# Base product of the first group of chunks in the form of the last group's, the next x loaded block by block, and a reordered beginning

## The chip, the cores and the metric

One core of a Trainium2 chip runs the whole kernel. The metric is the device time of one execution in microseconds (us), the median of several. TensorE (PE) multiplies, VectorE (DVE) and ScalarE (ACT) work elementwise, GpSimd (POOL) and SyncE (SP) mostly issue DMAs.

## The reference

```python
gate = x @ W_gate.T + lora(x); up = x @ W_up.T + lora(x)
act  = silu(gate) * up
y    = act @ W_down.T + lora(act)               # lora chosen per sequence
w2   = softmax(top_2(y @ gate_w.T))             # 8 experts, rank 16
out  = x + y @ base_w.T + base_b + 2 * sum_e w2[e] * (y @ lora_A[e].T) @ lora_B[e].T
```

x is 2048 rows of 1024 (8 sequences of 256), F is 2752, all in fp32. Each fp32 operand is split in a high part (rounded to fp32r) and a low part (the rest), and each product of two tiles is three matmuls: high by high, high by low, low by high.

## The kernel before

The rows are four chunks of 512. Two chunks make a group (`SUPERS` = 2 groups, `s` = 0 and 1). In a group, gate/up and down are computed for both chunks at once by a scheme with seven products of half-size blocks in place of eight (`A11, A12, S2, S1, S3, S4, A22`, with sums S of weight blocks and sums T of x blocks).

Weights stream in order of operations n. SP loads a slab into `raw` (4 places), ACT writes the high part of half a slab into one of `NS` = 6 places of `w` (`hi(n)`), DVE the low part (`lo(n)`), PE multiplies (`ready(n)` waits for `slab_ready`) and frees the place (`slab_used`). ACT and DVE therefore run up to five operations ahead of PE. One operation is 12 matmuls of 512 columns for a half slab in the down and base stages (24 where a whole output tile takes its two halves). The order of all other work of ACT, DVE, POOL and SP is written out by hand between the `hi` and `lo` of the operations; each engine takes its list in order.

Stages of a group: remainder and adapter products of x (`remainder(kk)`, `adapters(kk)`, 80 matmuls), the first gate/up pair, 20 further pairs, the down stage (positions `p` 0 to 77), and the base stage with router, experts and output.

**The beginning** (s = 0): x is loaded in 16 tiles, blocks B11, B12, B21, B22 for kk = 0 to 3. `x_sums_first(kk)` on DVE makes the four sums T1, T3, T2, T4 of each kk; `x_sum` (ACT, high) and `x_sum_whole` (DVE, low) split them. The first pair is special (`very_first_pair`): 96 plain matmuls with `t_lora(0)`, `t_lora(1)` and lora products between. `r_high`/`r_low` turn a `t_lora` result into `r_mv`; PE waits for `r_ready` 1 before `t_lora(1)` and for `r_ready` 2 before the last of its four operations. The second pair (i = 1) is in the seven-product form: A11, A12, then S2, for which PE waits on `copied` (ACT has copied A11's result from the bank, L783) and which ACT reaches only after `hi(16)`, the weight sum S4 that DVE makes in `calc_s4` (L1249).

**The base stage of the first group before** goes chunk by chunk (t = 0, 1): 8 steps of logits and low-rank products (40 matmuls), 8 output tiles of 24 matmuls (`base(m)`), 8 expert products of 3 (`experts(m)`). DVE adds bias, bank and the x tile that POOL loaded into one of three places (`evacuate`, L1484); POOL stores. Between them ACT and DVE split the x of the next group (B11, B12, B21, B22, T1).

**The base stage of the last group** does both chunks at once: 80 matmuls of logits and low rank, then seven products of 4 operations of 12 matmuls in the order `B_ORDER` (A11, S2, S1, S3, S4, A22, A12), 16 expert products after them; results are copied out and added on the way (`base_add`, L1400) and finished in `base_out` (L1405). `b` counts its operations 0 to 29: 2 of logits, then 28.

Of the kernel before, what the change touches and what calls it, by code (L numbers as in the profile page):

```python
# [5 lines left out]
P = 128  # L6
# [17 lines left out]
O_B = (O_D + 78, O_D + 78 + 2 * (KT + 1))  # L24
OPS = O_B[1] + 2 * (KT + 1)
# [17 lines left out]
U_B = (U_P1 + 14, U_P1 + 14 + KT + 1)  # L43
UNITS = U_B[1] + KT + 1
# [6 lines left out]
N_OPS = LAST * OPS + O_B[0] + 2 + 7 * HALF  # L51
U_BA, U_BB = (U_B[0] + 1, U_B[0] + 3, U_B[0] + 4, U_B[0] + 6), (U_B[0] + 2, U_B[0] + 5)
U_B4, U_B22, U_B12 = U_B[0] + 7, U_B[0] + 9, U_B[0] + 11
U_BEND = U_B[0] + 13
# [5 lines left out]
W_BASE_K = W_BASE + KT  # L60
# [20 lines left out]
RES = 3  # L81
WARM = 12
# [40 lines left out]
def base_at(o):  # L123
    q, kk = divmod(o - O_B[0] - 2, HALF)
    return B_ORDER[q], kk


def base_op(j, kk):
    return O_B[0] + 2 + HALF * B_ORDER.index(j) + kk


def unit_loads(u):
    v = u % UNITS
    if u // UNITS == LAST and v >= U_B[0]:
        return 1 if v == U_B[0] or v in U_BA else 2
    return 4 if v == U_AGU else 2 if v in (U_ADN, U_ADN + 1) or U_P1 <= v < U_B[0] else 1
# [6 lines left out]
def unit_last_op(u):  # L143
# [9 lines left out]
    elif v < U_B[0]:  # L153
        ph = [j for j in WITH_STD if U_STD[j] == v]
        o = std_op(ph[0], 1) if ph else max(down_op(A22, fp) for fp in range(PAIRS) if down_unit(A22, fp) == v)
    elif v < U_B[1]:
        o = O_B[0] + 2 * (v - U_B[0]) + 1
    else:
        o = O_B[1] + 2 * (v - U_B[1]) + 1
# [3 lines left out]
def build(nc, w_stream, a_gu, a_dn, b_gu, b_dn, lora_b, to_split, kept, x_t, idx, out):  # L163
# [5 lines left out]
    with ctx:  # L169
# [63 lines left out]
        res = (X[0], X[1], Z)  # L233
        s_sb, a_sb = Y[0], Y[1]
# [16 lines left out]
        ps_low, ps_gl, ps_lg, ps_wt = bank[1], bank[7], bank[4], bank[5]  # L251
        ps_lg8 = bank[1]
        ps_lows, ps_gls, ps_wts = (bank[1], bank[7]), (bank[4], bank[5]), (bank[4], bank[5])
        ps_out = [bank[0], bank[6], bank[2], bank[3], bank[1], bank[7], bank[0], bank[6]]
# [8 lines left out]
        t1_full = [sem(f"t_full_t1{kk}") for kk in range(HK)]  # L263
        t_full = {g: sem(f"t_full_{T_NAME[g]}") for g in (T2, T3, T4)}
# [22 lines left out]
        down_done, dn_hi, dn_ready = sem("down_done"), sem("dn_hi"), sem("dn_ready")  # L287
# [3 lines left out]
        out_done, out_evac = sem("out_done"), sem("out_evac")  # L291
        res_full = [sem(f"res_full{i}") for i in range(RES)]
        stored = [sem(f"stored{i}") for i in range(RES)]
        stored_last = sem("stored_last")

        bo_hi = {B12: xp_hi[B12], B21: xp_hi[B21], B22: xp_hi[B22], T1: t_hi[T1], T2: t_hi[T2], 7: t_hi[T3], T4: t_hi[T4]}
# [19 lines left out]
        def dn(t, half, k):  # L316
            return xr[:, (5 if t else 3) + k // HK, half, k % HK]
# [463 lines left out]
        def _(ae):  # L781
# [188 lines left out]
            for s in range(SUPERS):  # L970
# [136 lines left out]
                if s == LAST:  # L1107
                    break
# [1220 lines left out]
```

## Time and profile before

| | us |
|---|---|
| median of 3 runs | 1598.25 (1597.79 to 1599.18) |
| the profiled execution | 1598.88 |
| its span, first to last instruction | 1597.1 |
| PE busy | 1586.0 (99%), 6980 matmuls |
| DVE, ACT, POOL busy | 1074.7, 691.8, 143.6 |
| mean granted TensorE clock | 0.998 |

The execution's own time is 1.8 us over its span, which lies around the instructions. A PE that is busy is not a PE that starts a matmul as often as it can: ends are modelled, so what a piece of work took is read from the start of one piece to the start of the next.

### The profile page before, as it was taken

The page shows a single profiled execution, that of the slowest core. Times are in us where ns is not written, and L with a number is a line of the kernel's source. Part 1 is how long each engine was busy: PE and PEld are TensorE (multiplying, and loading weights), DVE is VectorE, ACT ScalarE, POOL GpSimd, SP SyncE. Part 2 cuts the span into 40 slices and gives each one's busy share as a digit, 9 for nine tenths or more (in the row PEclk, how much of TensorE's full clock was granted, in tenths as well). Part 3 has the DMA queues.
Part 4 walks back from the last instruction along what each step waited for, and adds up shares of the span by engine and source line. Part 5 has one row for each costly group of instructions (what it writes and reads, how often), then busy time and mean ns, then how long its engine had stood idle before and what let it go on. Part 6 is the DMA issues. An engine that isn't in the chain of part 4 may idle for free.

```text
span 1597.1 us, 19841 instructions
## 1 busy us (share of the span) xinstructions
PE 1586.0 (99%) x6980; PEld 1293.4 (81%) x6980; DVE 1074.7 (67%) x1751; ACT 691.8 (43%) x1226; POOL 143.6 (9%) x241
## 2 busy tenths in 40 slices
PE   8999999999999999999999999999999999999998
PEld 6888888888888888877887888888888888888787
DVE  7866666666668985554649666666666687557773
ACT  6444434443445454342435343443444454454440
POOL 0000000000000232001100000000000000000012
PEclk9999999999999999999999999999999999999999
DMA  6333333333367655445543333333333664334242
GB/s 207 105 111 107 112 112 112 113 111 104 102 218 231 217 178 192 158 160 182 193 158 106 111 106 104 108 113 112 113 112 112 230 206 139 99 119 157 87 132 106
DMA packets 93045, 221.76 MB, mean 139 GB/s; under 512 B 12626, under 2 KB 14802, under 8 KB 92946
## 3 DMA queue, kind: packets, MB, share of 16 engines
q1 hardware_dynamic: 75426, 163.07, 32.0%
q0 software_dynamic: 17520, 57.42, 9.7%
q8 instruction: 56, 0.92, 0.2%
q14 instruction: 43, 0.35, 0.1%
HBM read 171.16 MB, written 49.28 MB: 138 GB/s over the span
## 4 chain that ended last, share of the span: by engine, by line
PE 98%; DVE 1%; DMA 0%; issue 0%; ACT 0%; SPq 0%; POOLq 0%; POOL 0%; DVEq 0%
PE bank L1869 98%; DVE xr L1206 0%; DMA raw<-in_w_stream 0%; DVE w L1206 0%; PE bank L2143 0%; PE bank L2228 0%; DVE b_st L1289 0%; ACT w L783 0%; PE bank L2233 0%; PE bank L2149 0%; SPq L521 0%; DVE x_tile L1405 0%; DVE x_tile L1268 0%; DVE x_tile L1266 0%; DVE phl L1206 0%
## 5 line engine op out<-in xcount | busy, mean ns | idle before, releaser
L1869 PE MATMUL bank<-xr,w 128*128 128x512 f32 x6180 | 1447.1, 390 | 4.0 <-DVE xr L1206 2.0
L1869 PEld LDWEIGHTS bank<-xr,w 128*128 128x128 f32 x6180 | 1160.5, 188 | 253.4 <-issue 2.4
L1206 DVE TENSOR_TENSOR w<-raw,w 128x512 fp32r<-128x512 f32 (+1 forms) x245 | 165.9, 680 | 159.9 <-ACT w L783 159.4
L1206 DVE TENSOR_TENSOR w<-s_tmp,w 128x512 fp32r<-128x512 f32 x170 | 116.6, 688 | 190.4 <-ACT w L783 190.4
L783 ACT ACTIVATE w<-raw 128x512 fp32r<-128x512 f32 (+1 forms) x245 | 151.5, 621 | 208.5 <-PE bank L1869 199.9
L783 ACT ACTIVATE ev<-bank 128x512 f32<-128x512 f32 x139 | 82.0, 596 | 245.4 <-PE bank L1869 245.4
L783 ACT ACTIVATE w<-s_tmp 128x512 fp32r<-128x512 f32 x170 | 106.1, 626 | 127.7 <-PE bank L1869 64.7
L1206 DVE TENSOR_TENSOR xr<-x_tile,xr 128x512 fp32r<-128x512 f32 (+1 forms) x214 | 154.0, 737 | 1.3 <-ACT xr L783 1.2
L783 ACT ACTIVATE xr<-x_tile 128x512 fp32r<-128x512 f32 x220 | 131.3, 617 | 6.1 <-DVE x_tile L1266 2.2
L1206 DVE TENSOR_TENSOR w<-x_tile,w 128x512 fp32r<-128x512 f32 x100 | 74.6, 746 | 77.0 <-ACT w L783 76.1
L783 ACT ACTIVATE w<-x_tile 128x512 fp32r<-128x512 f32 x100 | 63.2, 632 | 140.8 <-PE bank L1869 140.8
L1869 PE MATMUL bank<-r_mv,b_st 128*128 128x512 f32 x208 | 68.9, 390 | 0.0
L1044 ACT ACTIVATE ev<-ev 128x512 f32<-128x512 f32 x40 | 25.3, 632 | 82.9 <-DVE ev L1539 82.9
L1206 DVE TENSOR_TENSOR stage<-ev,stage 128x512 fp32r<-128x512 f32 x84 | 57.2, 685 | 0.0
L783 ACT ACTIVATE stage<-ev 128x512 fp32r<-128x512 f32 x84 | 52.6, 628 | 4.8 <-DVE ev L1469 2.7
L1533 DVE TENSOR_TENSOR ev<-ev,bank 128x512 f32<-128x512 f32 x41 | 28.2, 687 | 28.2 <-PE bank L1869 28.1
L1869 PEld LDWEIGHTS bank<-r_mv,b_st 128*128 128x128 f32 x208 | 39.0, 188 | 8.5 <-DVE r_mv L1450 0.5
L1869 PE MATMUL bank<-stage,adn 128*64 128x512 f32 x168 | 45.4, 392 | 0.0
L701 POOL DMA_DIRECT2D op_d<-ev x20 | 11.0, 549 | 332.6 <-DVE ev L1469 206.0
L714 POOL DMA_DIRECT2D op_d<-t_tmp x60 | 32.4, 540 | 85.5 <-DVE t_tmp L1314 71.0
L783 ACT ACTIVATE b_st<-b_raw 128x512 fp32r<-128x512 f32 (+1 forms) x50 | 33.5, 674 | 4.5 <-DMA b_raw<-in_b_dn 4.5
L709 POOL DMA_DIRECT2D op_d<-ev x20 | 10.8, 540 | 265.1 <-DVE ev L1469 251.2
(177 smaller groups left out, 966.5 us busy)
## 6 DMA issues: line engine op xcount, KB each, us to landing
raw<-in_w_stream SPq DMA_DIRECT2D x109, 512.0 KB, 4.0
x_tile<-op_d SPq DMA_DIRECT2D x140, 256.0 KB, 2.7
op_d<-t_tmp POOLq DMA_DIRECT2D x80, 256.0 KB, 3.0
raw<-in_w_stream SPq DMA_DIRECT2D x72, 256.0 KB, 3.6
op_d<-ev POOLq DMA_DIRECT2D x60, 256.0 KB, 2.3
x_tile<-in_w_stream SPq DMA_DIRECT2D x60, 256.0 KB, 4.1
b_raw<-in_b_gu SPq DMA_DIRECT2D x88, 128.0 KB, 2.6
x_tile<-in_x_t SPq DMA_DIRECT2D x24, 256.0 KB, 6.3
```

What stands on the lines that cost most here:

```text
L701: pool.dma_start(op_d[s, fp, A11], X[0]).then_inc(op_stored[A11], 16)
L709: pool.dma_start(op_d[s, fp, A12], X[1]).then_inc(op_stored[A12], 16)
L714: pool.dma_start(op_d[s, fp, ph], t_tmp[:, k - 1]).then_inc(op_stored[ph], 16)
L783: return ae.activation(dst, src, ACT.Copy)
L1044: ae.activation(Y[i % 2], Y[i % 2], ACT.Silu).then_inc(silu_done, 1)
L1206: return ve.tensor_tensor(dst, src, high.bitcast(fp32), ALU.subtract)
L1533: ve.tensor_tensor(Y[i % 2], Y[i % 2], ps_e[:], ALU.add).then_inc(summed, 1)
L1869: return pe.matmul(ps, left, right, start=start, stop=stop, skip_group_check=True)
```

## The change

The first group's base stage now has the last group's form: the function `base(s)` on PE, ACT and DVE, `base_loads(s)` on SP and `base_results(s)` on POOL run for both groups, and the chunk-by-chunk form is gone. `x_next` on ACT and DVE places the splitting of the next x between its operations, each block after the product whose place it takes: B22 after S2, B21 after S1, T4 after S3, B11 after S4, B12 after A22; SP loads them in that order (`x_after`). T1 is split in the transition, where T4 was. POOL loads the x to be added into one set of four places, one after the other. PE starts the second group with `adapters(0)` and `adapters(1)`, and `remainder(0)` after the last output has left its bank. In both groups the high and low parts of B11 for the base stage move from p = 36 to p = 62.

The beginning: the remainder slab is loaded in two halves, the first one ahead of all x; ACT and DVE split it ahead of x; 8 warm-up matmuls instead of 12; the four `x_sums_first` are each done later, and the splitting of T2, T1 and T4 is moved into `very_first_pair`.

```diff
 RING = 6
-RES = 3
-WARM = 12
+WARM = 8
...
+            def x_after(s, j, b):
+                sp.wait_ge(slab_used, s * OPS + base_op(j, HALF - 1) + 1)
+                for kk in range(HK):
+                    x_plain(s + 1, b, kk)
...
             sp.dma_start(ids[:], idx).then_inc(idx_full, 16)
+            sp.dma_start(raw[:, U_REM, 0:HK * P], w_stream[W_REM, :, 0:HK * P]).then_inc(rem_first, 16)
             x_plains(0, 0, (B11, B12))
-            unit(0, U_REM, w_stream[W_REM])
+            sp.dma_start(raw[:, U_REM, HK * P:], w_stream[W_REM, :, HK * P:]).then_inc(raw_full[U_REM], 16)
...
-                    gate_up(s + 1, 0)
+                sp.wait_ge(slab_used, s * OPS + O_B + 2)
+                for kk in range(HK):
+                    x_plain(s + 1, B12, kk)
+                x_after(s, S2, B22)
+                base_loads_last(s)
+                x_after(s, S1, B21)
+                sp.wait_ge(b_sum, 4 * HALF * s + HALF)
+                x_sum(T1)
+                which[s + 1] = adapters(s + 1)
+                unit(s + 1, U_REM, w_stream[W_REM])
+                sp.wait_ge(slab_used, s * OPS + base_op(S3, HALF - 1) + 1)
+                x_sum(T4)
+                agu_unit(s + 1, which[s + 1])
+                x_after(s, S4, B11)
+                b_group(s + 1, 0, which[s + 1])
+                gate_up(s + 1, 0)
             sp.wait_ge(out_evac, CHUNKS * KT)
             sp.dma_start(out[2 * LAST, HALF - 1], C11_OUT[HALF - 1]).then_inc(stored_last, 16)
...
@@ -894,8 +869,8 @@
             ae.wait_ge(zeroed, 1)
             warm_silu()
+            hi(0)
             x_plains(0, 0, (B11, B12))
-            hi(0)
...
+                for kk in range(HK):
+                    x_sum(0, T2, kk)
                 r_high(0, 1)
                 hi(O_GU + 7)
+                for kk in range(HK):
+                    x_sum(0, T1, kk)
+                hi(O_GU + 8)
                 ae.wait_ge(slab_used, FIRST_LAST)
-                for kk in range(HK):
-                    x_sum(0, T3, kk)
+                for g in (T3, T4):
+                    for kk in range(HK):
+                        x_sum(0, g, kk)
                 ae.wait_ge(g1_done, 1)
                 ae.activation(X[0], ps_a[0][:], ACT.Silu).then_inc(copied, 3)
                 ae.wait_ge(g2_done, 1)
                 ae.activation(Y[0], ps_d[:], ACT.Silu).then_inc(silu_done, 2)
-                for j in range(8, 12):
+                for j in range(9, 12):
...
+            def x_next(s, b):
+                if 13 <= b < 17:
+                    x_plain(s + 1, B22, b - 13)
+                if 18 <= b < 22:
+                    x_plain(s + 1, B21, b - 18)
+                if 22 <= b < 26:
+                    x_sum(s + 1, T4, b - 22)
+                if 24 <= b < 28:
+                    x_plain(s + 1, B11, b - 24)
+                if 26 <= b < 30:
+                    if b == 26:
+                        ae.wait_ge(slab_used, s * OPS + base_op(A22, HALF - 1) + 1)
+                    x_plain(s + 1, B12, b - 26)
...
             x_plains(0, 0, (B21, B22))
-            x_sums_first(0)
             x_plains(0, 1)
             lo(2)
             lo(3)
-            x_sums_first(1)
+            x_sums_first(0)
             x_plains(0, 2)
-            x_sums_first(2)
             lo(4)
             x_plains(0, 3)
-            x_sums_first(3)
             ve.wait_ge(const_hi, 1)
             low_part(gw[:, :, EXPERTS:], eight(to_split_sb[:, C_GATE:C_GATE + KT * EXPERTS], EXPERTS), gw[:, :, 0:EXPERTS])\
                 .then_inc(const_ready, 1)
             lo(5)
-            x_sum_whole(T2)
+            x_sums_first(1)
             p_low(0, 0)
             p_low(0, 1)
...
+            def x_next(s, b):
+                if 14 <= b < 18:
+                    x_plain(s + 1, B22, b - 14)
+                if 19 <= b < 23:
+                    x_plain(s + 1, B21, b - 19)
+                if 23 <= b < 27:
+                    x_sum(s + 1, T4, b - 23)
+                if 25 <= b < 29:
+                    x_plain(s + 1, B11, b - 25)
+                if 27 <= b < 30:
+                    x_plain(s + 1, B12, b - 27)
+                    if b == 29:
+                        x_plain(s + 1, B12, HK - 1)
...
             def very_first_pair():
                 r_low(0, 0)
+                x_sums_first(3)
+                r_low(0, 1)
                 calc_s1(0, 1)
                 calc_s2(0, 1)
-                r_low(0, 1)
                 lo(O_GU + 7)
+                x_sum_whole(T2)
+                lo(O_GU + 8)
+                x_sum_whole(T1)
                 calc_s3(0, 1)
+                lo(O_GU + 9)
                 x_sum_whole(T3)
+                lo(O_GU + 10)
+                lo(O_GU + 11)
                 for kk in range(HK):
...
+                                ve.wait_ge(tmp_stored, 64 * HK)
                             ve.wait_ge(slab_used, at0 + std_op(A22, 1) + 1)
...
                             last.then_inc(slab_used, 1)
+                if s > 0:
+                    pe.wait_ge(out_evac, 2 * s * KT - HALF)
+                    adapters(0)
+                    adapters(1)
+                    pe.wait_ge(out_evac, 2 * s * KT)
                 remainder(0)
                 remainder(1)
-                if s > 0:
-                    pe.wait_ge(out_evac, 2 * s * KT)
-                adapters(0)
-                adapters(1)
+                if s == 0:
+                    adapters(0)
+                    adapters(1)
                 for kk in range(2, HK):
...
                 pe.wait_ge(d_sum, 16 * (s + 1))
-                if s == LAST:
-                    break
-                for t in range(2):
-                    c = 2 * s + t
-                    o = at0 + O_B[t]
-                    if t == 1:
-                        pe.wait_ge(out_evac, c * KT - 2)
-                    pe.wait_ge(const_ready, 1)
...
+                base(s)
```

On PE, in the first group's base stage right after the logits (`xr` holds the rows, `w` the weights, `route` the router's small products, `phl` and `low_t` the experts' input). Before, for one chunk:

```order
L1869 MATMUL bank<-xr,w 128x512 x27
L2143 MATMUL bank<-kept_sb,route 128x8 x4
L1869 MATMUL bank<-xr,w 128x512 x48
L2149 MATMUL bank<-kept_sb,route 128x128 x4
L1869 MATMUL bank<-xr,w 128x512 x24
L1869 MATMUL bank<-phl,b_st 128x512 x2
L1869 MATMUL bank<-phl,r_mv 128x512
```

Now, for both chunks:

```order
L1766 MATMUL bank<-xr,w 128x512 x15
L1866 MATMUL bank<-kept_sb,route 128x8 x4
L1866 MATMUL bank<-kept_sb,route_97 128x8 x4
L1766 MATMUL bank<-xr,w 128x512 x60
L1871 MATMUL bank<-kept_sb,route 128x128 x4
L1766 MATMUL bank<-xr,w 128x512 x12
L1871 MATMUL bank<-kept_sb,route_97 128x128 x4
L1766 MATMUL bank<-xr,w 128x512 x147
L1766 MATMUL bank<-low_t_95,b_st 128x512 x2
L1766 MATMUL bank<-low_t_95,r_mv 128x512
```

The 2 x 8 x 24 = 384 base matmuls became 7 x 4 x 12 = 336; logits, experts and router keep their number. With the four warm-ups PE's list is 6928 matmuls and transposes long instead of 6980.

On DVE, in the beginning, from the low parts of the operations after the first `b_st` to the sum S4 (the last row). Before:

```order
L1206 TENSOR_TENSOR xr<-x_tile_59,xr 128x2048
L1450 SCALAR_TENSOR_TENSOR r_mv<-r_mv,kept_sb,bank 64x256 x4
L1231 TENSOR_TENSOR s_tmp<-raw 128x512
L1237 TENSOR_TENSOR s_tmp<-s_tmp,raw 128x512
L1450 SCALAR_TENSOR_TENSOR r_mv<-r_mv,kept_sb,bank 64x256 x4
L1206 TENSOR_TENSOR w<-raw,w 128x512
L1242 TENSOR_TENSOR s_tmp<-raw 128x512
L1206 TENSOR_TENSOR xr<-t_raw,xr 128x2048
L1206 TENSOR_TENSOR xr<-x_tile_61,xr 128x512 x4
L1206 TENSOR_TENSOR w<-raw,w 128x512
L1206 TENSOR_TENSOR w<-s_tmp,w 128x512 x3
L1249 TENSOR_TENSOR s_tmp<-raw,s_tmp 128x512
```

Now, first the part up to the second `r_mv` (`x_tile_62` is x of kk = 3):

```order
L1393 SCALAR_TENSOR_TENSOR r_mv<-r_mv,kept_sb,bank 64x256 x4
L1210 TENSOR_TENSOR x_tile_59<-x_tile_62 128x512
L1211 TENSOR_TENSOR t_raw<-x_tile_62 128x512
L1213 TENSOR_TENSOR x_tile_63<-x_tile_62,x_tile_59 128x512
L1215 TENSOR_TENSOR x_tile_61<-x_tile_62,x_tile_63 128x512
L1393 SCALAR_TENSOR_TENSOR r_mv<-r_mv,kept_sb,bank 64x256 x4
```

and then, down to S4:

```order
L1178 TENSOR_TENSOR s_tmp<-raw 128x512
L1184 TENSOR_TENSOR s_tmp<-s_tmp,raw 128x512
L1154 TENSOR_TENSOR w<-raw,w 128x512
L1154 TENSOR_TENSOR xr<-x_tile_63,xr 128x2048
L1154 TENSOR_TENSOR w<-raw,w 128x512
L1154 TENSOR_TENSOR xr<-x_tile_59,xr 128x2048
L1189 TENSOR_TENSOR s_tmp<-raw 128x512
L1154 TENSOR_TENSOR w<-s_tmp,w 128x512
L1154 TENSOR_TENSOR xr<-t_raw,xr 128x2048
L1154 TENSOR_TENSOR w<-s_tmp,w 128x512 x2
L1154 TENSOR_TENSOR xr<-x_tile_61,xr 128x512 x4
L1196 TENSOR_TENSOR s_tmp<-raw,s_tmp 128x512
```

The sums of kk = 3 stand between the two `r_mv`, and the splits of T2 and T1 (the two 128x2048 on `x_tile_63` and `x_tile_59`) and both first weight sums stand behind the second `r_mv`, ahead of S4.

On DVE, in the last product (A12) of the first group's base stage (`x_tile_61`: T4, `x_tile_51`: B11, `x_tile_53`: B12; the `kept_sb` rows are outputs; before, the names are `x_tile_59` for T1 and `ev` for an output). At the end of the second chunk before:

```order
L1206 TENSOR_TENSOR xr<-x_tile_59,xr 128x512
L1484 SCALAR_TENSOR_TENSOR ev<-bank,kept_sb,ev 128x512
L1206 TENSOR_TENSOR w<-raw,w 128x512
L1206 TENSOR_TENSOR w<-raw,w 128x8x32 x2
L1484 SCALAR_TENSOR_TENSOR ev<-bank,kept_sb,ev 128x512
```

Now:

```order
L1154 TENSOR_TENSOR w<-raw,w 128x512
L1154 TENSOR_TENSOR xr<-x_tile_61,xr 128x512
L1154 TENSOR_TENSOR xr<-x_tile_51,xr 128x512
L1352 SCALAR_TENSOR_TENSOR x_tmp<-bank,kept_sb,x_tmp 128x512 x4
L1154 TENSOR_TENSOR w<-raw,w 128x8x32 x2
L1154 TENSOR_TENSOR xr<-x_tile_51,xr 128x512
L1154 TENSOR_TENSOR xr<-x_tile_53,xr 128x512
```

Four outputs leave in one piece here, behind one low part of weights and two of x; before, single outputs alternated with low parts.

## Rows read from the trace of the kernel before

**Rows 1.** The page: TensorE's busy time, and the chain that ended last, by engine

```profile
PE 1586.0 (99%) x6980; PEld 1293.4 (81%) x6980; DVE 1074.7 (67%) x1751; ACT 691.8 (43%) x1226; POOL 143.6 (9%) x241
...
PE 98%; DVE 1%; DMA 0%; issue 0%; ACT 0%; SPq 0%; POOLq 0%; POOL 0%; DVEq 0%
```

**Rows 2.** The chain in order of time, first group's base stage: start, us, what

```profile
705.01 11.11 PE bank L1869 x48
...
716.55 47.40 PE bank L1869 x208
...
764.93 11.11 PE bank L1869 x48
```

**Rows 3.** Timeline, last group's base stage, without a wait: start, us, engine, instruction

```profile
1539.64 18.52 PE L1869 MATMUL bank<-xr,w 128*128 128x512 f32 x81
```

**Rows 4.** Stretches of 2 us, PE: length, busy (count), granted clock, DMA share, GB/s

```profile
14.00:16.00 2.00, 1.59 (x5) 0.70 1.03 323
16.00:18.00 2.00, 2.00 (x6) 0.50 0.99 365
18.00:20.00 2.00, 2.00 (x10) 0.95 1.05 404
```

**Rows 5.** Timeline of the beginning, with the idle time before a piece and its releaser

```profile
2.60 5.49 PE L1869 MATMUL bank<-r_mv 128*128 128x512 f32 x12 [2.60 <-POOL r_mv L751]
...
3.86 0.63 ACT L783 ACTIVATE xr<-x_tmp 128x512 fp32r<-128x512 f32 x1 [1.08 <-DMA x_tmp<-in_x_t]
...
7.96 1.15 ACT L783 ACTIVATE w<-raw 128x512 fp32r<-128x512 f32 x2 [2.57 <-DMA raw<-in_w_stream]
...
11.04 0.68 DVE L1263 TENSOR_TENSOR x_tile<-x_tmp 128x512 f32<-128x512 f32 x1
...
13.28 1.34 ACT L783 ACTIVATE w<-raw 128x256 fp32r<-128x256 f32 x4 [0.72 <-DMA raw<-in_a_gu]
13.58 2.49 DVE L1206 TENSOR_TENSOR xr<-x_tile,xr 128x512 fp32r<-128x512 f32 x4
...
14.41 22.72 PE L1869 MATMUL bank<-xr,w 128*128 128x512 f32 x92 [2.02 <-DVE xr L1206]
...
25.06 0.42 ACT L783 ACTIVATE cgu<-to_split_sb 128x256 fp32r<-128x256 f32 x1 [2.39 <-DMA kept_sb<-in_kept]
```

**Rows 6.** Timeline, first and second pair of the first group

```profile
41.23 1.96 DVE L1450 SCALAR_TENSOR_TENSOR r_mv<-r_mv,kept_sb,bank 64x256 fp32r<-64x256 f32 x4
...
44.48 1.55 ACT L783 ACTIVATE r_mv<-bank 64x256 fp32r<-64x256 f32 x4 [4.81 <-PE bank L1869]
...
49.92 2.20 ACT L783 ACTIVATE xr<-t_raw 128x512 fp32r<-128x512 f32 x4 [3.23 <-PE bank L1869]
...
52.21 2.29 DVE L1206 TENSOR_TENSOR xr<-t_raw,xr 128x2048 fp32r<-128x2048 f32 x1 [2.85 <-issue]
...
54.42 2.49 DVE L1206 TENSOR_TENSOR xr<-x_tile,xr 128x512 fp32r<-128x512 f32 x4
...
56.98 8.32 PE L1869 MATMUL bank<-xr,w 128*128 128x512 f32 x36
...
59.24 0.68 DVE L1249 TENSOR_TENSOR s_tmp<-raw,s_tmp 128x512 f32<-128x512 f32 x1
...
60.55 0.58 ACT L783 ACTIVATE ev<-bank 128x512 f32<-128x512 f32 x1
...
68.09 0.57 ACT L783 ACTIVATE ev<-bank 128x512 f32<-128x512 f32 x1
...
69.00 5.62 PE L1869 MATMUL bank<-xr,w 128*128 128x512 f32 x24
```

**Rows 7.** Groups of instructions in the transition, 832 to 850 us, PE: idle time, releasers

```profile
L1869 PE MATMUL bank<-xr,w 128*128 128x512 f32 x63 | 15.4, 393 | 0.7 <-ACT ev L783 0.4 <-issue 0.2
```

**Rows 8.** Timeline, last group's base stage: outputs on DVE; and the page's x loads on SP

```profile
1563.55 2.72 DVE L1405 SCALAR_TENSOR_TENSOR x_tile<-bank,kept_sb,x_tile 128x512 f32<-128x512 f32 x4
...
x_tile<-in_x_t SPq DMA_DIRECT2D x24, 256.0 KB, 6.3
```

More of the change, by code:

```diff
@@ L1047, in _ @@
                 d0 = at0 + O_D
-                for p in range(O_B[0] - O_D):
+                for p in range(O_B - O_D):
                     hi(d0 + p + LEAD)
@@ L1572, in very_first_pair @@
                 for kk in range(HK):
                     x_sum(0, T4, kk)
-                for j in range(8, 12):
-                    lo(O_GU + j)
                 calc_s4(0, 1)
@@ L1669, in _ @@
                 d0 = at0 + O_D
-                for p in range(O_B[0] - O_D):
+                for p in range(O_B - O_D):
                     if p == 0:
@@ L1925, in adapters @@
                         ready(n)
+                        for g in ((B11, B21), (B12, B22))[t]:
+                            pe.wait_ge(x_ready[g], 2 * HK * s + kk + 1)
                         both = w[:, n % NS].rearrange("p a n -> p (a n)")
@@ L2161, in _ @@
-            o, c = LAST * OPS + O_B[0], 2 * LAST
-            def logits_and_low(t, g, k):
-                n = o + k // HK
-                for half in range(2):
-                    mm(ps_gls[t][0:2 * EXPERTS, :], gw[:, k], bo(g, half, k % HK), start=k + half == 0, stop=k == KT - 1 and half == 1)
-                return three(ps_lows[t][:], op_tile(n, 0, k % HK), op_tile(n, 1, k % HK), bo(g, 0, k % HK), bo(g, 1, k % HK), k == 0, k == KT - 1)
-            def experts8(ps, t, m):
-                cols = slice(m * P, (m + 1) * P)
-                return three(ps[:], b_st[:, cols], lora_lo[:, cols], low_hl[t][:, 0], low_hl[t][:, 1], m >= HALF and t == 1, True)
@@ L2173, in _ @@
-            pe.wait_ge(const_ready, 1)
-            ready(o)
-            for kk in range(HK):
-                pe.wait_ge(dn_ready, c * KT + kk + 1)
-                logits_and_low(0, B11, kk)
-                pe.wait_ge(bo_ready[B12], SUPERS * HK + kk + 1)
-                last = logits_and_low(1, B12, kk)
-            last.then_inc(slab_used, 1)
-            ready(o + 1)
-            for t, g in ((1, B22), (0, B21)):
-                for kk in range(HK):
-                    pe.wait_ge(bo_ready[g], SUPERS * HK + kk + 1)
-                    last = logits_and_low(t, g, HK + kk)
@@ L2242 @@
+                base(s)
 _OUT = (CHUNKS, KT, P, TOK)
```

855 lines of the change are left out of this document (341 added, 514 removed).

## The prediction

> **What bounds the kernel now.** I read first the page's busy times and its chain: TensorE is busy for 1586.0 of 1597.1 us, and 98% of the chain is TensorE [rows 1]. So a change gains by fewer matmuls or fewer waits of TensorE, and work added to VectorE or ScalarE costs only where TensorE comes to wait for it. Next, what a matmul costs: not its 390 ns of modelled duration, but the distance of starts. In the last group's base stage 81 matmuls in a row take 18.52 us [rows 3]; the last one starts 0.39 before the end, so the distance is (18.52 - 0.39) / 80 = 0.2266 us. Then the granted clock: it is full everywhere but in the beginning and at the very end. After TensorE had stood idle for 2.02 us ahead of 14.41 [rows 5] the clock was at 0.5, the lower level (1.2 GHz), through 16 to 18 us, and the shares of the stretches around (0.70, 0.95) put its fall at 14.8 and its return at 18.2: 3.4 us at half, 1.7 us of work lost [rows 4]. Last, the timeline of the beginning and of the two places where the new order puts work ahead of something that TensorE waits for.
>
> **The change part by part, against the profiled execution (1598.88 us, span 1597.1).**
>
> *Fewer matmuls in the first group's base stage.* 384 base matmuls become 336; logits, experts and router stay. 48 x 0.2266 = **-10.9 us**. In the old form each run of 48 matmuls between the router's steps took 11.11 us [rows 2], where 48 distances are 10.88, so there were small waits of 0.2 us twice (the run of 208, 47.40, has only 0.3 more than its 47.13). The last group's form does the same without a wait [rows 3]: **-0.4 us**.
>
> The Trainium skill (TensorE: Matmul & The Clock Gate, section Back-to-back issue gap) gives two other prices for 512 columns: about 131 ns sustained and 216 ns isolated. The saving would be 6.3 or 10.4 us by these; the row's 226.6 ns is for this very mix of weight loads and fp32r matmuls and decides.
>
> *The next x inside the base stage.* ScalarE gets 20 high parts and VectorE 20 low parts, at 0.61 us each (four in 2.49 [rows 6] with 0.08 overlap) 12 us, from operation 13 of 30 on, against 16 operations of 2.72 us and the expert products, 54 us. I walked VectorE through the last group's rows with these added: it reaches every `lo` in time, since that is due five operations (13.6 us) ahead of TensorE. The one place without such a lead is A12. There TensorE wants the four outputs of C21 gone after two operations, 24 x 0.2266 = 5.4 us after it starts A12. VectorE can start its `lo` only 0.7 us in (ScalarE's high part comes first), then has three low parts (1.8) and four outputs (2.72 for four [rows 8]): 5.3 us, and what a semaphore takes comes on top. **+0.3 us**, between 0 and, if a load of B11 is late as well, some 3 (a rival below). The outputs of C22, 4.9 us of VectorE work later, have 8.1 us. C11's outputs leave under the 16 matmuls of `adapters(0)` and `adapters(1)` (3.6 us), which is what their move is worth. The loads: B22, B21, T4 and B11 are issued 2 to 4 operations (5.4 to 11 us) before ScalarE takes them; an x load lands 6.3 us after its issue in the median [rows 8], and ScalarE itself is five operations ahead. The adapter's and gate's slabs are behind the B11 loads in SP's queue, and have 10 us or more.
>
> *The transition.* TensorE waits here for 0.7 us before its `xr` products [rows 7], at the tail of one chain: free places, then 8 splits of sums, then `phl`. T1 replaces T4 among the eight, T4's load is gone from this place; the new wait for the stores of the outputs ends long before. 0, at most 0.5 either way.
>
> *p = 62 for B11.* 4 x 0.61 us on each of ScalarE and VectorE while both have about a third free; 0. The added wait of VectorE at p = 76 for POOL's stores is over some 50 us before: 0.
>
> *The beginning.* First what TensorE would gain. Before, 104 matmuls are done at 37.13, 12 ahead of the idle time and 92 in the piece [rows 5]. Counted back, 37.13 - 104 x 0.2266 = 13.56: TensorE is as late as if it had started then and never waited. Now the first half slab is first in the queue and lands like the first x tile, at 3.86; the real products can begin at 2.60 + 8 x 0.4575 = 6.3, when the warm-ups (12 in 5.49) end. They then trickle, since x lands no faster than before. The low parts of kk = 1 no longer stand behind the four sums of kk = 0 (11.04 to 13.58, 2.54 us). The next to be late are the adapters' weights: they landed at 13.28, one more DMA issue ahead of them makes that 13.7, and with a high and a low part (0.7 and 0.7) the 25th matmul can start at 15.1; counted back, 9.7, and the x of kk = 2, behind the sums of kk = 0, makes it 9.9. TensorE would be 3.7 us ahead.
>
> But what is late next is VectorE's list. Its anchor is a load that does not move: ScalarE gets `kept` at 25.06 [rows 5] because the bytes ahead of it are the same; `gw` follows on VectorE at 26.0. From there: gw and lo(5) 0.9, four sums 2.53, two `phl` 1.2, lo(6) 0.6, two `b_st` 1.35, lo(7) 0.6, four sums 2.53: 35.7. `r_mv` 2.0 (its input is there at 36.0): 38.0. Sums of kk = 3, 2.53: 40.5. Now ScalarE must split T2 (2.20) before its second `r_mv` (1.55) [rows 6]: 44.3. VectorE's `r_mv`: 46.3. TensorE wants that at 9.9 + 160 x 0.2266 = 46.1, so nothing is lost yet. Then VectorE has, up to S4, two weight sums 1.3, five low parts 3.0, three whole splits at 2.21 (52.21 to 54.42) 6.6, one sum 0.6, the four of T4 2.4, S4 0.6: 14.6, which gives 60.9; ScalarE's high part and copy (1.2) end at **62.1**. TensorE wants to start S2 of the second pair at 9.9 + 216 x 0.2266 = 58.9. It waits 3.2 us; before, that product started at 56.98 + 24 x 0.2266 = 62.42, with the copy done at 61.13 and no wait [rows 6]. Of 3.7 us 0.3 is left.
>
> And the tail of this chain comes later than before: S4 ends at 60.9 against 59.92, and all that ScalarE and VectorE do behind it, down to the copy at 68.09, hangs on it. This copy then ends at 69.7, and the product S3 that needs it, which started at 69.00, starts then: 0.7 later than before. Besides, TensorE's 3 us of idling is more than the 2.02 us after which the clock was at half. If it falls again for 3.4 us, the 28 matmuls between end at 62.1 + 6.3 + 1.7 = 70.1, 1.1 later than before, and more if part of the slow stretch lies behind them. I take **+1.0 us**; ends: -3.7 (nothing of the chain binds) and +2.5.
>
> The Trainium skill (TensorE: Matmul & The Clock Gate, section HAM oscillation) says that a TensorE which waits for data between bursts is throttled again; the rows at 14 to 18 us agree. By this rule the slow piece comes in each longer wait.
>
> **Sum:** -10.9 - 0.4 + 0.3 + 0 + 1.0 = -10.0 us. The span would be 1587.1, the profiled execution 1588.9, and against the median of 1598.25 (0.6 below the profiled one) **1588.3**.
>
> **The rivals.**
>
> (a) The beginning keeps its gain: VectorE's list is faster than I count, or less of it is in front of S4. -10.9 - 0.1 - 3.7 gives 1583.6. For it: the order there was written for an earlier TensorE. Against: the 14.6 us of work behind the second `r_mv` is a count of instructions. 1 in 10.
>
> (b) The first group's base stage waits in A12: outputs of C21 behind low parts of x, and these behind a late load of B11, which is issued only when S4 is done, 5.4 us before ScalarE takes it, while a load takes 6.3 us. With a wait of 3.5 us there: 1591.8. 3 in 20.
>
> (c) A second slow clock: the waits at 59 us and in the transition each bring one, or the trickling start does (then the chain of `r_mv` starts later as well and all behind it shifts). 1.7 to 3.4 us more: 1590.0 to 1591.7. 1 in 10.
>
> (d) Slower than before. SP takes its list in order and now waits in it for S2, S1, S3 and S4 to end. If x blocks land L us after ScalarE should take them, ScalarE's high parts behind them wait, and TensorE after 13.6 us of lead. The change is slower from L = 13.6 + 10.0 = 23.6 us on; with 30 it is 16.4 us later, 1604.7. The median load of 6.3 us is far below. 1 in 50. That the change doesn't do what it says is excluded by the lists of instructions: 52 matmuls fewer.
>
> **How the numbers follow.** The forecast (1586 to 1590) has 63 in 100, (a) 10, (b) 15, (c) 10, (d) 2. The range from 1585.2 to 1591.8 takes in the forecast, most of (b) and (c), and part of the way to (a). Within 0.2% (3.2 us, about what a measurement of this kernel can tell from no change) lies only an accumulation of (b), (c) and a bad beginning: 3 in 100; slower 2; faster 95.
>
> **What would show it.** In the profile of after: 6928 instructions on TensorE; a base stage of the first group 11 us shorter, without waits but a few tenths in A12; in the beginning a real matmul at about 6.3 us, and a wait of about 3 us around 59 to 62 us, ended by ScalarE's copy `ev<-bank` after VectorE's S4; perhaps the clock at 0.5 behind it. No such wait, or S2 of the second pair well before 62 us, would make the beginning's term wrong; a wait of over 1 us between the logits and the adapters of the second group, the base stage's.

## Result: 7.7 us faster, and the profile after

| | before | after |
|---|---|---|
| median, 6 runs each | 1599.22 us (1597.79 to 1600.02) | 1591.57 us (1590.54 to 1593.02) |
| profiled execution, its span | 1598.88, 1597.1 us | 1590.54, 1588.8 us |
| TensorE matmuls | 6980 | 6928 |

The ratio is 0.9953, 95% interval 0.9943 to 0.9964. The forecast was 1588.3 us (range 1585.2 to 1591.8): the time is 3.3 us above it, just inside the range and outside the 1586 to 1590 us that the prediction held most likely.

The page after has the lines that answer to [rows 1]: TensorE is as full as before, with 52 matmuls less.

```profile
PE 1574.7 (99%) x6928; PEld 1282.3 (81%) x6928; DVE 1105.3 (70%) x1797; ACT 701.6 (44%) x1247; POOL 144.2 (9%) x241
...
PE 94%; ACT 1%; DVE 1%; DMA 1%; issue 1%; SPq 0%; POOLq 0%; POOL 0%; ACTq 0%; DVEq 0%
```

The chain of the changed kernel in order of time (start, us, what) answers to [rows 2]. It runs through the first group's base stage, the transition, and the last group's base stage.

```profile
69.94 641.77 PE bank L1766 x2825
711.70 1.88 PE bank L1866 x16
713.58 13.83 PE bank L1766 x60
...
731.06 86.18 PE bank L1766 x380
...
818.58 5.37 DMA x_tile<-t_d
```

```profile
837.73 657.95 PE bank L1766 x2896
1495.68 1.88 PE bank L1866 x16
1497.55 15.43 PE bank L1766 x60
```

The same places in the chain of the kernel before:

```profile
847.57 657.88 PE bank L1869 x2896
1505.45 1.88 PE bank L2228 x16
1507.33 13.83 PE bank L1869 x60
```

Two things are to be seen. TensorE starts the long piece of 2896 matmuls at 837.73 us; before, the same piece started at 847.57. Up to here 9.8 us are won. Then the last group's base stage, whose code is the same in both kernels, takes 15.43 us for the piece of 60 matmuls behind the router's short ones (L1866), and the first group takes 13.83 for the same piece. Before, the last group took 13.83 as well. So 1.6 us were lost where nothing was changed. The stretches of TensorE there (length, busy and count, granted clock, DMA share, GB/s) show why:

```profile
1497.00:1498.00 1.00, 1.00 (x7) 0.91 0.00 0
1498.00:1499.00 1.00, 1.00 (x4) 0.50 0.00 0
1499.00:1501.00 2.00, 2.00 (x6) 0.50 0.84 250
1501.00:1502.00 1.00, 1.00 (x5) 0.88 0.85 242
```

TensorE did not wait. It ran at the lower level (1.2 GHz) for 3.4 us, right behind the row of 16 short matmuls.

The beginning, timeline of the changed kernel (start, us, engine, instruction, idle time before it and its releaser), answers to [rows 5, 6]:

```profile
6.18 0.89 PE L1766 MATMUL bank<-xr,w 128*128 128x512 f32 x3
...
14.69 18.65 PE L1766 MATMUL bank<-xr,w 128*128 128x512 f32 x80 [1.05 <-DVE w L1154]
33.17 1.07 PE L1766 MATMUL bank<-phl,cgu 128*128 128x512 f32 x4
...
60.44 0.68 DVE L1196 TENSOR_TENSOR s_tmp<-raw,s_tmp 128x512 f32<-128x512 f32 x1
...
61.75 0.58 ACT L762 ACTIVATE ev<-bank 128x512 f32<-128x512 f32 x1
...
62.38 3.02 PE L1766 MATMUL bank<-xr,w 128*128 128x512 f32 x12 [2.95 <-ACT ev L762]
...
69.94 5.30 PE L1766 MATMUL bank<-xr,w 128*128 128x512 f32 x22 [0.64 <-ACT ev L762]
```

In the kernel before, the same product of `phl` started later:

```profile
36.97 1.07 PE L1869 MATMUL bank<-phl,cgu 128*128 128x512 f32 x4
```

TensorE starts its real work at 6.18 us and is 3.8 us ahead at 33.17. It gives the lead back in a wait of 2.95 us and some shorter ones, and starts the product S3 of the second pair at 69.94, 0.94 us later than before.

### The profile page after: what moved, and what is told of

Its sections match the earlier page's. It is cut to its first block, busy times and chain, and to the rows that moved or that the text cites. A ratio compares the mean times of both kernels' runs of the same rounds, so it can differ in the third digit from the quotient of the medians.

```text
span 1588.8 us, 19853 instructions
## 1 busy us (share of the span) xinstructions
PE 1574.7 (99%) x6928; PEld 1282.3 (81%) x6928; DVE 1105.3 (70%) x1797; ACT 701.6 (44%) x1247; POOL 144.2 (9%) x241
## 4 chain that ended last, share of the span: by engine, by line
PE 94%; ACT 1%; DVE 1%; DMA 1%; issue 1%; SPq 0%; POOLq 0%; POOL 0%; ACTq 0%; DVEq 0%
PE bank L1766 94%; ACT xr L762 1%; DMA x_tile<-t_d 0%; DVE xr L1154 0%; DMA raw<-in_w_stream 0%; PE bank L1866 0%; DVE r_mv L1393 0%; ACT r_mv L762 0%; DVE w L1154 0%; PE bank L1871 0%; ACT w L762 0%; SPq L536 0%; ACT phl L762 0%; ACT ev L762 0%; DVE x_tile L1352 0%
## 5 line engine op out<-in xcount | busy, mean ns | idle before, releaser
L1766 PEld LDWEIGHTS bank<-xr,w 128*128 128x128 f32 x6116 | 1147.9, 188 | 255.3 <-ACT ev L762 6.3
L1154 DVE TENSOR_TENSOR w<-s_tmp,w 128x512 fp32r<-128x512 f32 x176 | 120.9, 688 | 197.4 <-ACT w L762 197.4
L1154 DVE TENSOR_TENSOR w<-raw,w 128x512 fp32r<-128x512 f32 (+1 forms) x223 | 150.5, 678 | 99.3 <-ACT w L762 98.8
L762 ACT ACTIVATE w<-raw 128x512 fp32r<-128x512 f32 (+1 forms) x223 | 137.6, 620 | 167.8 <-PE bank L1766 156.8
L762 ACT ACTIVATE w<-s_tmp 128x512 fp32r<-128x512 f32 x176 | 109.8, 626 | 135.1 <-PE bank L1766 68.1
L1154 DVE TENSOR_TENSOR xr<-x_tile,xr 128x512 fp32r<-128x512 f32 (+1 forms) x230 | 163.1, 727 | 2.0 <-ACT xr L762 1.9
L762 ACT ACTIVATE xr<-x_tile 128x512 fp32r<-128x512 f32 x236 | 140.6, 618 | 11.5 <-DVE x_tile L1213 4.7
L691 POOL DMA_DIRECT2D op_d<-ev x20 | 11.0, 551 | 334.1 <-DVE ev L1412 247.5
L711 POOL DMA_DIRECT2D x_tile<-in_x_t x8 | 4.3, 550 | 356.7 <-PE bank L1766 356.7
```

The source lines that it names most:

```text
L691: pool.dma_start(op_d[s, fp, A11], X[0]).then_inc(op_stored[A11], 16)
L711: pool.dma_start(C11_X[n], x_t[c, n]).then_inc(bx_full[0], 16)
L762: return ae.activation(dst, src, ACT.Copy)
L1154: return ve.tensor_tensor(dst, src, high.bitcast(fp32), ALU.subtract)
L1766: return pe.matmul(ps, left, right, start=start, stop=stop, skip_group_check=True)
```

## Experiments

Each kernel was timed in 5 rounds beside the kernel before, on one chip per batch. Single executions of one kernel spread by 1 to 4.5 us, so the medians tell apart about 1 us. For what is smaller the profiles are compared stage by stage.

**The changed kernel once more.** No edit.

> The changed kernel once more, unedited. Theory: the 1.6 us that its last group's piece of 60 matmuls took too long (15.43 against 13.83 us) is a stretch of TensorE's clock at the lower level, which falls in some executions and not in others and not always there. This profile should show the piece of 60 at 13.83 us unless the granted clock is 0.5 in it, and slow stretches of 3.4 us elsewhere; median 1591.5, single times 1590 to 1593.5. Rival: the changed kernel waits there for something each time; then the piece takes 15.4 us again with the clock at full. In the beginning both expect the wait of 2.9 us ended by ScalarE's copy at about 62.4 us and the one of 0.6 us at 69.9 us.

Measured: 1591.71 us (1588.75 to 1593.24), ratio 0.9953 (0.9939 to 0.9966). Its chain:

```profile
714.17 13.83 PE bank L1766 x60
...
1497.37 13.83 PE bank L1766 x60
```

The piece of 60 has 13.83 us in both groups: nothing waits there by design. This execution had its slow stretch elsewhere, behind the wait at 59 to 62 us:

```profile
60.00:62.00 2.00, 0.00 (x0) 1.00 0.00 0
62.00:64.00 2.00, 1.53 (x4) 0.57 0.00 0
64.00:66.00 2.00, 2.00 (x7) 0.58 0.93 168
```

S3 of the second pair then starts at 70.70 us, 0.8 later than in the first profile.

**The two halves of the change.** old_begin is the changed kernel with the old order of the beginning:

```diff
-WARM = 8
+WARM = 12
-            sp.dma_start(raw[:, U_REM, 0:HK * P], w_stream[W_REM, :, 0:HK * P]).then_inc(rem_first, 16)
             x_plains(0, 0, (B11, B12))
-            sp.dma_start(raw[:, U_REM, HK * P:], w_stream[W_REM, :, HK * P:]).then_inc(raw_full[U_REM], 16)
+            unit(0, U_REM, w_stream[W_REM])
...
+            for g in (T2, T1, T4):
+                for kk in range(HK):
+                    x_sum(0, g, kk)
             p_high(0, 0)
```

The splits and sums of ScalarE and VectorE up to the second pair follow the old lists throughout (shown for one place). begin_only is the kernel before with the same edits the other way round.

> The changed base stage with the old beginning (12 warm-ups, first slab in one load behind the first x tiles, the old order of splits and sums up to the second pair). Theory (the terms of the sum): -10.9 for 48 matmuls, -0.4 and +0.3 for waits, nothing for the transition: about 11 us below the kernel before, 1588.3, and 1 us or more below the changed kernel, since the beginning costs. The product S3 of the second pair starts at 69.0 us. Rival: the beginning costs nothing or gains (its wait of 2.9 us hides a gain that this run would show as lost): at or above the changed kernel, 1591 to 1592.

> The kernel before with the new beginning alone; its base stages are the old ones. Theory: +0.9 us by TensorE's start of S3 of the second pair at 69.94 against 69.00 us, so 1600.1 against 1599.2, within the noise of the comparison; waits of 2.9 us at 62.4 and 0.6 us at 69.9 us, ended by ScalarE's copy. If the clock falls behind the wait in most executions: 1601 to 1602. Rival: the gain of 3.7 us at the start stays: 1595.5.

Measured: old_begin 1589.50 us, ratio 0.9936 (0.9923 to 0.9950), 2.1 us below the changed kernel. begin_only 1602.01 us, ratio 1.0018 (1.0009 to 1.0027), which is 1.4 to 4.3 us above the kernel before. So all of the gain is the base stage's, and the new beginning costs, more than the 0.94 us of the two first profiles. The chain of old_begin has the slow piece in both groups:

```profile
711.88 15.43 PE bank L1761 x60
...
1496.90 15.44 PE bank L1761 x60
```

**S4 ahead of T4's low parts.**

```diff
                 lo(O_GU + 11)
+                calc_s4(0, 1)
                 for kk in range(HK):
                     x_sum(0, T4, kk)
-                calc_s4(0, 1)
```

> The changed kernel, but VectorE takes the sum S4 of the second pair ahead of the four low parts of T4 (one line moved). Theory: TensorE's wait of 2.95 us at 59.4 us hangs on VectorE's list: S4 at 60.44 holds ScalarE's high part and behind it the copy. 2.4 us earlier (four low parts) it releases TensorE at about 60.0, a wait of 0.5 us is left, and the second wait, whose chain runs on from there, shrinks too: S3 of the second pair starts 2.4 us earlier, at 67.5, and the median falls by 2.4 us to about 1589.1, below both kernels. Rival 1: T4's low parts, now the later ones, are what TensorE waits for next, and 1 us or less is gained. Rival 2: the wait is for another thing that ended at the same time, and nothing is gained.

Measured: 1592.33 us (1589.64 to 1593.62), no gain. The wait of 2.95 us shrank to 0.53, as expected, but three others took its place, as the expectation's first rival had it (timeline, TensorE):

```profile
59.88 3.01 PE L1766 MATMUL bank<-xr,w 128*128 128x512 f32 x12 [0.53 <-ACT ev L762]
63.66 0.50 PE L1766 MATMUL bank<-r_mv,b_st 128*128 128x512 f32 x1 [0.77 <-DVE b_st L1236]
...
67.98 1.10 PE L1766 MATMUL bank<-stage,adn 128*64 128x512 f32 x4 [1.04 <-issue]
69.80 2.56 PE L1766 MATMUL bank<-xr,w 128*128 128x512 f32 x10 [0.71 <-ACT ev L762]
```

The chain of waits of this kernel, from 57 us to S3, shows what they hang on:

```profile
57.93 0.69 DVE s_tmp L1196
58.62 2.41 DVE xr L1154 x4
...
61.06 0.69 DVE ev L1602
61.75 0.60 DVE ev L1603
62.34 0.61 DVE w L1154
...
62.97 4.54 DMA raw<-in_w_stream
...
69.27 0.49 ACT ev L762
```

VectorE's list as a whole binds: only when its low part at 62.34 frees the place in `raw` can the next slab be loaded (4.54 us), and ScalarE has that slab's high part ahead of the copy that S3 needs. S4 and T4's four low parts stand ahead of that low part in either order, so changing their order moved S3 by 0.14 us only.

**The router's short products.** router_split gives them in two rows of 8 matmuls, router_double does them twice in one row of 32.

```diff
-                        if j == A11 and kk == 0:
+                        if j == A11 and kk < 2:
...
-                            for a in range(8):
+                            for a in range(4 * kk, 4 * kk + 4):
...
-                            last.then_inc(lg_done, 1)
+                            if kk == 1:
+                                last.then_inc(lg_done, 1)
```

```diff
-                            for a in range(8):
+                            for a in tuple(range(8)) * 2:
```

> The changed kernel with the eight short router products of each group (8 columns each, 16 matmuls in one row, 1.88 us) given in two halves of four, the second half one operation (2.7 us) later. Theory: the drop of TensorE's clock that follows the row of 16 (seen in the last group or in both in four of five profiles of kernels that have it; never after the old form's rows of 8) comes from the row of 16 and goes: both groups' pieces behind the router run at full clock, 60 matmuls' worth in 13.8 us, and the median falls by 1.6 us for each drop that is gone, some 2 us, to 1589.5. VectorE's routing starts 2.7 us later, which is less than the 4.5 us or so it had in hand before the next step of the router. Rival: the drops come whatever the row is (the piece takes 15.4 us again at a clock of 0.5), median 1591.6. Second rival: the later routing is waited for, 1 to 3 us more.

> The changed kernel with the eight short router products of each group done twice (the second time over the same places), 32 short matmuls in one row instead of 16. Theory (the row of short matmuls makes the clock fall): besides 2 x 1.9 us for the matmuls themselves, the drop now comes in each execution and in both groups: 2 x 1.6 us against about half as many now; 3.8 + 1.5 = 5.3 us above the changed kernel, 1597, and the profile has two stretches of 3.4 us at 0.5 that begin at or just behind the rows. Rival (the drops have nothing to do with the row): + 3.8 us alone, 1595.4, with drops in one group, both or none as before.

Measured: router_split 1591.08 us (1589.13 to 1591.79). Its chain in the last group, and the clock there:

```profile
1497.51 0.98 PE bank L1866 x8
1498.50 2.94 PE bank L1766 x12
1501.44 0.98 PE bank L1866 x8
1502.42 11.11 PE bank L1766 x48
```

```profile
1499.00:1501.00 2.00, 2.00 (x10) 1.00 0.01 2
1501.00:1503.00 2.00, 2.00 (x13) 1.00 0.93 263
```

No slow stretch in either group, and the later routing is not waited for. The two rows cost a little: 0.98 + 2.94 + 0.98 + 11.11 = 16.01 us against 1.88 + 13.83 = 15.71. That is 0.3 us in each group, which the expectation had left out. The median fell by only 0.5 us where 2 were expected. Three pairs of kernels differ by this edit alone: router_split and the changed kernel (-0.5 us), both and r_first (-1.5), old_split and old_begin (-0.8), the last two below. Each of these differences is near what the medians can tell, so the price of a drop is taken from the traces. router_double took 1598.03 us at the median, but in two clusters: three of 11 executions at 1594.0 and eight from 1597.7 to 1600.3. The profiled one was of the lower cluster, with a slow piece (15.44 us) in the first group and none in the last. So a drop in each execution, which was expected, did not come. The upper cluster (mean granted clock mostly 0.994 or 0.995, against 0.996 to 0.999 for the changed kernel) lost more than one drop per row can explain; its profile wasn't taken.

**The second r_mv first.** ScalarE and VectorE each get one reordering:

```diff
                 r_high(0, 0)
+                r_high(0, 1)
                 for kk in range(HK):
                     x_sum(0, T2, kk)
-                r_high(0, 1)
...
                 x_sums_first(3)
-                r_low(0, 1)
                 calc_s1(0, 1)
                 calc_s2(0, 1)
+                r_low(0, 1)
```

> The changed kernel; in the beginning ScalarE takes its part of the second r_mv ahead of the four high parts of T2, and VectorE the two weight sums S1 and S2 ahead of its part of it. Theory: what binds up to 70 us is VectorE's list as a whole behind the idle time of 3.89 us in which it waits for ScalarE's r_mv (40.5 to 44.4 us). ScalarE now has r_mv at 42.2 instead of 44.4, VectorE fills 1.3 us of its idle time with the sums, and everything behind comes about 2.8 us earlier: S4 at 57.6, TensorE's wait at 59.4 us falls from 2.95 to 0.5 us at most, the product S3 of the second pair starts at 67.1 instead of 69.94 us, and the median falls by 2.8 us (2 to 3.5) to 1588.8. Rival: another chain (loads, ScalarE's splits of T2, which come later) takes over and 1 us or less is gained.

> The changed kernel with both edits, r_first and router_split. Theory: the two gains are at different places and add up: -2.8 and some -2 us, median 1586.8, below every kernel so far; no wait of 2.9 us in the beginning, so no drop of the clock behind it either. Rival: the gain of the one is lost at the other or at the transition: 1588.8 or above.

Measured: r_first 1590.80 us (1590.27 to 1593.12), both 1589.26 (1588.29 to 1590.35), ratio 0.9938 (0.9925 to 0.9952). Expected were 1588.8 and 1586.8. TensorE's wait was still there, 3.02 us in r_first and 3.01 in both, and S3 started at 70.96 and 69.93 us; the expectation for r_first had 67.1. The theory was half right: VectorE's first idle time went, and a new one came (timeline of r_first, VectorE and ScalarE):

```profile
51.41 0.69 DVE L1189 TENSOR_TENSOR s_tmp<-raw 128x512 f32<-128x512 f32 x1
54.20 0.69 DVE L1154 TENSOR_TENSOR w<-s_tmp,w 128x512 fp32r<-128x512 f32 x1 [2.10 <-ACT w L762]
```

```profile
52.56 0.60 ACT L936 ACTIVATE ev<-bank 128x512 f32<-128x512 f32 x1
53.06 0.59 ACT L938 ACTIVATE ev<-bank 128x512 f32<-128x512 f32 x1
53.54 1.67 ACT L762 ACTIVATE w<-s_tmp 128x512 fp32r<-128x512 f32 x3
```

The next low part needs ScalarE's high part. That stands behind the splits of T1, T3 and T4 and two SiLU (L936, L938), and ScalarE works through these without a gap from 45.66 us on; no wait for TensorE stands among them. VectorE's time won ahead of that point is spent waiting at it.

**The base stage by itself, without slow clocks.** before_split is the kernel before with the router's row of 16 (last group) in two rows; old_split is old_begin with router_split's edit.

> The kernel before, with the eight short router products of the last group given in two rows of 8 matmuls instead of one of 16 (the only such row it has). Theory: the drop of the clock behind that row comes in a part of its executions (the kernel before spreads from 1597.2 to 1601.3 us) and goes with the row: the median falls by some 0.8 us, half of 1.6, to 1598.4, and the highest single time by more, with no stretch at 0.5 in the last group's base stage. Rival: the drops have nothing to do with the row, 1599.2.

> The changed base stage with the old beginning, and the router's products in two rows of 8: the edit of the base stage by itself, with no clock drop behind the router in either group. Against before_split it leaves the terms of the sum alone: -10.9 for 48 matmuls, -0.4 and +0.3 for waits. Theory: 11.0 us below before_split, 1587.4, and 2 us below old_begin (1589.5), whose profile had two drops of 1.6 us. Rival: the step of the base stage is worth less than counted (9.7 us, as old_begin against the kernel before had it): 1588.7.

Measured: before_split 1598.91 us beside 1598.55 for the kernel before, ratio 1.0000 (0.9991 to 1.0009): 0.8 us can't be told in this interval, and 0.3 of it is paid for the second row. Inconclusive. old_split 1588.68 us, 10.2 below before_split, between the 11.0 of the theory and the 9.7 of the rival. Stage by stage (table in the next section) the base stage gave 10.9 us, which is 48 x 0.2266, as both kernels pay for two short rows there; the transition took 1.1 back.

**Both, and VectorE's order.**

```diff
+                x_sum_whole(T3)
                 lo(O_GU + 9)
-                x_sum_whole(T3)
                 lo(O_GU + 10)
                 lo(O_GU + 11)
+                calc_s4(0, 1)
                 for kk in range(HK):
                     x_sum(0, T4, kk)
-                calc_s4(0, 1)
```

> The kernel with both edits (second r_mv first, router in two rows), and in VectorE's list of the second pair T3's low part ahead of the low part of operation 9, and S4 ahead of T4's four. Theory: with r_mv early, VectorE idles 2.10 us at 51.2 to 53.3 us for ScalarE's high part of operation 9, which stands behind two SiLU; T3's 2.2 us of work fills that. S4 is then at about 56.6 us and TensorE's wait of 3 us at 59 us is gone (under 0.3); VectorE's list down to the copy ahead of S3 ends 2.1 us earlier, S3 of the second pair starts at 67.8 instead of 69.9 us. Median 2.1 us below both's 1589.3: 1587.2. Rival 1: as with s4_early the work moved behind S4 is waited for further down and under 1 us is gained. Rival 2: nothing is gained before the clock stays full there.

Measured: **1587.00 us** (1586.57 to 1587.34), ratio 0.9923 (0.9909 to 0.9936), where 1587.2 was expected; the fastest of all, 4.6 us below the changed kernel. VectorE makes S4 at 55.07 us instead of 60.44, and TensorE does not wait at 59 us (timeline):

```profile
55.07 0.69 DVE L1196 TENSOR_TENSOR s_tmp<-raw,s_tmp 128x512 f32<-128x512 f32 x1
```

```profile
53.02 8.32 PE L1766 MATMUL bank<-xr,w 128*128 128x512 f32 x36
...
65.13 1.11 PE L1766 MATMUL bank<-stage,adn 128*64 128x512 f32 x4 [0.84 <-issue]
66.93 5.73 PE L1766 MATMUL bank<-xr,w 128*128 128x512 f32 x24 [0.70 <-ACT ev L762]
```

The 36 matmuls run in one piece, as in [rows 6]. S3 starts at 66.93 us, 2.1 us earlier than before the change and 3.0 earlier than after it. The profile has no slow stretch but the one at the very end, and the spread of the five times is 0.8 us instead of 4.5.

## Why the prediction came out 3.3 us low

The profiles are cut at the same points in all kernels. Start of S3 of the second pair; start of the router's row in the first group; end of the first group's base stage; start of the piece of 2896. All in us:

| | S3 starts | to the router | router to end of base | to the piece of 2896 |
|---|---|---|---|---|
| before | 69.00 | 635.02 | 120.11 | 23.44 |
| before_split | 68.93 | 635.02 | 120.10 | 22.76 |
| begin_only | 70.31 | 635.20 | 120.10 | 22.91 |
| after | 69.94 | 641.76 | 102.37 | 23.66 |
| after_again | 70.70 | 641.60 | 102.36 | 23.00 |
| router_split | 71.31 | 641.59 | 102.68 | 24.05 |
| old_split | 68.91 | 641.59 | 102.68 | 23.83 |
| both_order | 66.93 | 641.79 | 102.67 | 23.77 |

(End of base: where the chain's piece of 210, or of 366 matmuls in 83.01 us, ends; where the piece is one of 380, its start and 83.01. The kernels with two rows of 8 pay their 0.3 us here. In both forms this end lies some 66 matmuls behind the last expert product, so the columns compare the same work.)

*The base stage: right in its sum, two small terms off.* (641.76 + 102.37) - (635.02 + 120.11) = -11.0 us (-11.2 with after_again); the prediction's terms were -10.9, -0.4 and +0.3. The price of a matmul by distance of starts, 0.2266 us, held. The wait in A12 that was put at 0.3 did not show: 366 matmuls in 83.01 us is the pace of the last group's 288 in 65.33 (78 more by 0.2266 are 17.67, which makes 83.00). Nor was the 0.4 a matter of waits that the last group's form is free of: there, too, the 60 matmuls behind the router's row take 13.83 us where 60 distances are 13.60. Some 0.2 us is paid behind each short row in both forms. The new form has one such row (1.88 us) in place of two (0.98 each), which is worth 0.3.

*The beginning: right in its mechanism, too small in size.* By the first two profiles it cost 0.94 us where +1.0 stood, and the lead was 3.8 us where 3.7 stood. Each step of the list came out within 0.5 us: real products from 6.18 us (6.3), the 25th matmul at 14.69 (15.1), S4's end at 61.1 (60.9), the copy's end at 62.3 (62.1), S3 at 69.94 (69.7 to 70.1). But a single profile is one draw. With the new beginning S3 started at 69.94, 70.70, 70.31, 71.31 and 69.76 us (after, after_again, begin_only, router_split, router_double), mean 70.4; with the old one at 69.00, 68.41, 68.93 and 68.91 (before, old_begin, before_split, old_split), mean 68.8. The difference is **+1.6 us**. A part is the slow clock behind TensorE's wait of 3 us, which came in 4 of the 7 profiles that have this wait; the prediction named it as a rival. With it S3 starts 8.2 to 8.4 us behind the end of the wait, without it 7.5 to 7.6, so it costs 0.7. Without it (after, begin_only, router_double) S3 started at 70.0 on average, 1.2 later than with the old beginning. By the Trainium skill (TensorE: Matmul & The Clock Gate, section HAM oscillation) a TensorE that waits for data between bursts is throttled again. The runs agree in these 4 of 7; in the other three the granted clock stayed at 1.00 behind the same wait. With s4_early and both_order, where the wait is 0.5 us or gone, there was no drop at that place. Another part is when the adapters' weights can be used: the 25th matmul starts between 14.43 and 15.27 us in these five. The medians put the beginning at +2.1 (after against old_begin) and +2.9 (begin_only); what of this is more than 1.6 is within their uncertainty.

*The transition: missed.* It was put at 0, at most 0.5. The three kernels with the old base stage need 23.04 us on average, the ten with the new one 23.63 (23.00 to 24.05): **+0.6 us**. In seven of the ten the chain goes through the load of T2 (5.37 us at 818.58 in the changed kernel's rows above) and then the splits and `r_mv`; in the other three, and in the kernel before, it goes through VectorE's splits and `phl` without a load. The wait for this load is in all thirteen profiles: ScalarE stands for it 0.94 to 1.86 us with the old base stage (1.86 in the kernel before) and 1.40 to 2.48 with the new one. It binds in just the seven profiles where that is 2.07 us or more, and there TensorE starts the product that needs `r_mv` 0.3 to 0.65 us later, counted from the product of `phl`. These seven need 23.8 us on average, the other three new ones 23.2. The prediction looked at T1's and T4's loads and at the splits, and not at T2's load. Why it lands later, and what takes the rest of the 0.6 us, is not shown; no run changed the load.

*The clock behind the router: missing from the list.* The prediction took the last group's form to the first group without asking what its one row of 16 short matmuls does that the old form's two rows of 8 don't. Rows of 16 stand at 12 places in seven profiles, and in 8 of them the clock was at 0.5 for 3.4 us in the piece behind, which took 15.4 instead of 13.8 us. Rows of 8 stand at 24 places in seven profiles: not once. Six of the 24 are the old form's single rows; the other 18 are nine pairs, each in place of one row of 16. The change adds one row of 16: 8/12 x 1.6 = **+1.1 us** on average. Between the two first profiles it was 1.6, since the changed kernel had the drop in its last group, where the kernel before happened to have none. Rival (c), a second slow clock, to which the prediction gave 1 in 10 and 1590.0 to 1591.7 us, held in its size; one of its places, the wait at 59 us, was right for a part of the executions, and the dearer one was not on its list.

With the means: -11.0 + 1.6 + 0.6 + 1.1 = -7.7 us, as measured (1591.57 - 1599.22 = -7.65). The terms are means of few profiles, each uncertain by some tenths, so that they meet the medians to 0.1 is luck. The forecast had -10.0. Its base was, besides, 1.0 lower than the kernel before in more runs (1598.25 of 3 runs against 1599.2 of 6): the rest of the 3.3 us. That the time lies in the stated range is luck in part as well: the upper bound of 1591.8 was the price of rival (b), a wait in A12 that did not come.

Rivals (a), (b) and (d) fell: the wait ended by the copy is there, A12 has no wait, and the loads on SP's queue cost no more than the 0.6 above.

## What to carry to other kernels

When an edit lets an engine start earlier, follow the list of the engine that feeds it to its end: here 3.8 us of lead became a loss, since VectorE's list was as long as before and fuller, and moving one entry of it (S4) only moved the waits. It took three reorderings of ScalarE's and VectorE's lists together to turn the loss into a gain. And when a stage's form is copied to a second place, count what it does to the clock as well as its instructions, over several profiles: a drop of 1.6 us that comes in two places of three may be seen in none or in both of two traces.

## What the runs showed of the hardware

- The granted clock fell with TensorE busy without a gap. What ran ahead of it was a row of 16 short matmuls (8 columns each, with a weight load of 16 rows, 1.88 us in all). It did so at 8 of 12 such places, each time for 3.4 us, at a price of 1.6 us. Two rows of 8, with 12 full matmuls between them, never had it at nine places, and took 0.3 us more. A row of 32 had it at one place of two, so a longer row did not make it certain. What in the row brings it is not shown.
- A wait of 3 us brought a drop in 4 of 7 profiles; its price was 0.7 us, less than the 1.6 of work lost, because without the drop TensorE waited another 0.6 to 0.7 us for the copy ahead of S3. In the old beginning a wait of 2.0 to 2.2 us brought a drop in three of four profiles (before, before_split, old_split, and not old_begin).
- Of the changed forms, those with fewer such places repeated better: 0.8 us of spread for both_order (5 runs), 1.2 for old_split, against 4.5 for the changed kernel on the same number of runs. These places are not all of it: before_split, without a row of 16 and without the wait of 3 us, spread by 2.7 in 11 runs.
